# A two-expert layer on one core: expert weights as the stationary operand, tiles of 256 tokens, and separate buffers for the residual's normalisation

**Profiler page.** How to read it: one execution, slowest core, us unless ns; L and a number is a source line. 1 busy time by engine, 2 the same in 40 slices (tenths; PEclk the granted TensorE clock), 3 DMA queues, 4 the chain that set the end, 5 groups by cost and what they waited for, 6 DMA issues and landing times. The chain is left out here.

```text
span 1958.2 us, 35153 instructions
## 1 busy us (share of the span) xinstructions
PE 1762.1 (90%) x10549; PEld 1057.9 (54%) x10550; DVE 1271.6 (65%) x2059; ACT 924.2 (47%) x1480; POOL 1497.0 (76%) x904
## 2 busy tenths in 40 slices
PE   6569999999999999999999999999999958888840
PEld 6435555555555555555555555555555447777730
DVE  6666666666676566666666676666676236666658
ACT  4314554455445445544554454445445425555544
POOL 2048998899899889978997998889878935666643
PEclk9759999999999999999999999999999979999975
DMA  9110000000000000000000000000000023333346
GB/s 268 41 41 5 11 9 12 20 9 6 14 21 11 13 16 11 9 12 19 10 7 14 20 10 15 15 10 11 1 12 1 1 65 110 113 113 110 109 120 185
DMA packets 119907, 78.37 MB, mean 40 GB/s; under 512 B 10954, under 2 KB 113762, under 8 KB 119538
## 3 DMA queue, kind: packets, MB, share of 16 engines
q1 hardware_dynamic: 99760, 50.87, 9.4%
q0 software_dynamic: 8704, 17.91, 2.7%
q10 hardware_dynamic: 11332, 7.97, 1.3%
HBM read 44.37 MB, written 32.09 MB: 39 GB/s over the span
## 5 line engine op out<-in xcount | busy, mean ns | idle before, releaser
L714 POOL TENSOR_TENSOR psum<-psum,probs 128x1024 f32<-128x1024 f32 x384 | 913.5, 2379 | 129.1 <-ACT probs L756 105.3
L813 DVE TENSOR_REDUCE mx<-mxb 128x2 f32<-128x1024 f32 x512 | 621.2, 1213 | 440.6 <-PE mxb L926 440.2
L756 ACT ACTIVATE probs<-st 128x1024 f32<-128x1024 f32 x512 | 497.6, 1024 | 322.5 <-PE st L978 316.7
L992 PE MATMUL ov<-probs,V 128*64 128x512 f32 x2048 | 497.0, 606 | 3.4 <-ACT o_raw L763 3.0
L854 DVE RECIPROCAL rsum<-rsum 128x128 f32<-128x128 f32 x256 | 238.8, 936 | 40.9 <-ACT rsum L769 40.9
L926 PE MATMUL mxb<-kh,qh 64*128 64x512 f32 x1024 | 236.5, 457 | 30.3 <-DVE mx L813 20.3
L992 PEld LDWEIGHTS ov<-probs,V 128*64 128x64 f32 x2048 | 124.7, 136 | 240.4 <-issue 215.2
L1206 POOL DMA_INDIRECT y_scratch<-ys,xs x136 | 132.0, 970 | 123.7 <-DVE ys L1366 98.8
L976 PE MATMUL st<-qh,kh 64*128 64x512 f32 x1024 | 204.9, 396 | 0.0
L976 PE MATMUL st<-qh,kl 64*128 64x512 f32 x1024 | 203.3, 393 | 0.0
L978 PE MATMUL st<-mT,ones_k 64*128 64x512 f32 x1024 | 203.0, 392 | 0.0
(11 more groups left out here) (214 smaller groups left out, 2378.1 us busy)
## 6 DMA issues: line engine op xcount, KB each, us to landing
xs<-slot_scratch SPq DMA_DIRECT2D x136, 64.5 KB, 1.8
r<-y_scratch SPq DMA_DIRECT2D x32, 256.0 KB, 3.3
xin<-in_L_attn_x SPq DMA_DIRECT2D x8, 512.0 KB, 5.4
xn_scratch<-xnorm ACTq DMA_DIRECT2D x8, 512.0 KB, 5.9
xb<-xn_scratch SPq DMA_DIRECT2D x8, 512.0 KB, 5.0
att_scratch<-y SPq DMA_DIRECT2D x8, 512.0 KB, 3.2
yq<-att_scratch SPq DMA_DIRECT2D x16, 256.0 KB
xnq<-xn_scratch SPq DMA_DIRECT2D x16, 256.0 KB
```

Source lines behind the costliest of these rows:

```text
L714: nc.gpsimd.tensor_tensor(psum8[:, u % 2, :], a0, probs[:, (8 * u + kt) % NP, :], ALU.add).then_inc(acc_done, 1)
L756: nc.scalar.activation(probs[:, s % NP, :], st[:, s % 2, :, :], ACT.Exp, scale=SCALE).then_inc(exp_done, 1)
L813: nc.vector.tensor_reduce(mx[:, :, m // 2, m % 2], mxb[:, :, :], AX.X, ALU.max).then_inc(mx_free, 1)
L992: last = pe.matmul(ov[head(j), :], V[:, kt, c0:c0 + DH], probs[:, s % NP, half(j)], start=(kt == 0), stop=(kt == NKT - 1))
```

**Timings so far.**

| | us |
|---|---|
| device time, median of 3 runs (1957.05 to 1960.81) | 1959.16 |
| the profiled execution's own time | 1960.15 |
| its span | 1958.2 |
| end of the first stage's chain on VectorE (its last instruction starts) | 88.67 |
| third stage: first load of slots issued | 1585.82 |
| third stage: `b12` set to zero on GpSimd, before its load | 3.51 |
| fourth stage: first load of expert rows issued | 1891.64 |

**Reference program.**

```python
# x: (8, 1024, 128) f32; 8 experts, DFF 256, each token takes the 2 experts with the largest gate
def _moe(x, Wg, W1, b1, W2, b2, W3, b3):
    ...
    gout = xt @ Wg.T
    topv, topi = jax.lax.top_k(gout, K)
    w = jax.nn.softmax(topv, axis=-1)
    comb = jnp.einsum('tke,tk->te', jax.nn.one_hot(topi, E, dtype=x.dtype), w)
    g = jnp.einsum('th,efh->etf', xt, W1) + b1[:, None, :]
    v = jnp.einsum('th,efh->etf', xt, W2) + b2[:, None, :]
    h = jax.nn.silu(g) * v
    eo = jnp.einsum('etf,ehf->eth', h, W3) + b3[:, None, :]
    out = jnp.einsum('eth,te->th', eo, comb)
...
xn = _layernorm(x, axis=-1)
s = _L0_attn_ref(xn, ...)   # 8-head attention, then (layernorm(y) * gamma + beta + xn) / sqrt(2)
g = _silu(_L0_ffn_ref(xn, ...))   # the experts above
return x + s * g
```

**Patch.** The experts' stage takes 72 tiles of 256 slots instead of 136 of 128. The weights W1 and W2 stay plain FP32 and are the stationary operand: four matmuls of 256 columns give g and v already transposed, so h needs no transpose and no copy, and the biases are added per partition by ScalarE and VectorE instead of by a matmul. ScalarE copies the current expert's 512 weight columns into `w_now` for each tile and adds 1 to the tanh in an operation of its own; the factor 0.5 goes into W3. The split of the weights and tokens in two parts goes. The residual's normalisation takes eight token tiles per group, in `yq`, `yn` and `yg` one after the other, spread over more than one group. The empty slots of each expert are filled by sixteen scatters with one wait at the end instead of eight with a wait each.

```diff
     NE, F = b1.shape
-    NTILE = 2 * NT + NE
+    TT = 2 * P
+    NTILE = NT + NE
     assert NE == 8 and F == 2 * P and NT * NE == HALF
...
+        pad_slots = sb("pad_slots", [P, 2, NE], U32)
+        b1T = sb("b1T", [P, 2, NE])
+        b1T_half = sb("b1T_half", [P, 2, NE])
+        b2T = sb("b2T", [P, 2, NE])
...
-                    nc.scalar.activation(w12_hi[:, e, :], wps[:, e % 2, :], ACT.Copy).then_inc(wt_hid, 1)
+                    nc.scalar.activation(w12[:, e, :], wps[:, e % 2, :], ACT.Copy).then_inc(wt_free, 1)
                     act.wait_ge(w3_done, e + 1)
-                    nc.scalar.activation(w3T_a[:, e, :, :], w3ps[:, 0:F], ACT.Copy).then_inc(w3_free, 1)
+                    nc.scalar.activation(w3T_a[:, e, :, :], w3ps[:, 0:F], ACT.Copy, scale=0.5).then_inc(w3_free, 1)
...
-                    if steps[0] % 2 == 0 and steps[0] // 2 <= NE:
-                        split_expert(steps[0] // 2 - 1)
-
-                def split_expert(e):
-
-                    dve.wait_ge(wt_hid, e + 1)
-                    nc.vector.tensor_tensor(w12_lo[:, e, :], wps[:, e % 2, :], w12_hi[:, e, :].bitcast(F32),
-                                            ALU.subtract).then_inc(wt_free, 1)
...
-                for e in range(NE):
-                    nc.gpsimd.iota(pad_rows[:, D:ROW].bitcast(U32), [[1, 1]], base=DUMMY + e * P,
-                                   channel_multiplier=1).then_inc(pad_ids, 1)
-                    pool.wait_ge(pad_ids, e + 1)
-                    pool.indirect_dma_start(slot_dram[:, :], bass.IndirectOffsetOnAxis(pad_slots[:, e:e + 1], 0),
-                                            pad_rows[:, :], None).then_inc(pads_in, 16)
-                    pool.wait_ge(pads_in, 16 * e + 16)
+                pad_rows = oT[:, 1:NPAIR, :].rearrange("p a s -> p (a s)")[:, 0:2 * NE * ROW].rearrange("p (n r) -> p n r", r=ROW)
+                nc.gpsimd.memset(pad_rows[:, :, 0:D], 0.0).then_inc(pad_ids, 1)
+                nc.gpsimd.iota(pad_rows[:, :, D].bitcast(U32), [[P, 2 * NE]], base=DUMMY, channel_multiplier=1).then_inc(pad_ids, 1)
+                pool.wait_ge(pad_ids, 2)
+                for n in range(2 * NE):
+                    pool.indirect_dma_start(slot_dram[:, :], bass.IndirectOffsetOnAxis(pad_slots[:, n // NE, n % NE:n % NE + 1], 0),
+                                            pad_rows[:, n, :], None).then_inc(pads_in, 16)
+                pool.wait_ge(pads_in, 16 * 2 * NE)
...
+            QC = NT // (NTILE // GROUP - 1)
+            assert QC == 8
...
-                b12 = sb("b12", [P, NE, 2 * F], F32R, c_)
-                ones_r = sb("ones_r", [P, P], F32R, c_)
...
+                yq = sb("yq", [P, QC, D], F32, c_)
+                yn = sb("yn", [P, QC, D], F32, c_)
+                yg = sb("yg", [P, QC, D], F32, c_)
+                xnq = sb("xnq", [P, QC, D], F32, c_)
...
+                xs = sb("xs", [P, RING, 2, ROW], F32, c_)
+                xsT = sb("xsT", [P, 2, TT], F32, c_)
+                w_now = sb("w_now", [P, 2, 2 * F], F32, c_)
+                th = sb("th", [P, 2, 2, TT], F32, c_)
+                th1 = sb("th1", [P, 2, 2, TT], F32, c_)
+                gated = sb("gated", [P, 2, 2, TT], F32, c_)
+                hT = sb("hT", [P, 2, 2, TT], F32, c_)
+                ys = sb("ys", [P, RING, 2, D], F32, c_)
                 xtp = ps("xtp", [P, 2, HALF], ctx=c_)
-                gv = ps("gv", [P, 2, 2 * F], ctx=c_)
-                hTp = ps("hTp", [P, 2, HALF], ctx=c_)
+                gp = ps("gp", [P, 2, 2, TT], ctx=c_)
+                vp = ps("vp", [P, 2, 2, TT], ctx=c_)
...
                     def after(J, k):
 
-                        if k == 5 and not (isinstance(J, int) and J == 0):
-                            sp.wait_ge(q_free, J)
-                            sp.dma_start(yq[:, :, :], span(att_flat, (J - 1) * QT, QT)).then_inc(q_in, 16)
-                            sp.dma_start(xnq[:, :, :], span(xn_flat, (J - 1) * QT, QT)).then_inc(q_in, 16)
-                            sp.dma_start(span(xres, (J - 1) * QT, QT), span(x_flat, (J - 1) * QT, QT)).then_inc(x_in, 16)
+                        if k == 4 and not (isinstance(J, int) and J == 0):
+                            if not (isinstance(J, int) and J == 1):
+                                sp.wait_ge(q_free, J)
+                            sp.dma_start(xnq[:, :, :], span(xn_flat, (J - 1) * QC, QC)).then_inc(xn_in, 16)
+                            sp.dma_start(span(xres, (J - 1) * QC, QC), span(x_flat, (J - 1) * QC, QC)).then_inc(x_in, 16)
+                        if k == 5 and not (isinstance(J, int) and J == NTILE // RING - 1):
+                            if not (isinstance(J, int) and J == 0):
+                                sp.wait_ge(q_normed, J)
+                            sp.dma_start(yq[:, :, :], span(att_flat, J * QC, QC)).then_inc(q_in, 16)
...
                         pool.sem_inc(turns, 1)
-                        pool.indirect_dma_start(y_dram[:, :], bass.IndirectOffsetOnAxis(xs[:, k, D:ROW].bitcast(U32), 0),
-                                                ys[:, k, :], None).then_inc(ys_out[k], 16)
+                        for r in range(2):
+                            pool.indirect_dma_start(y_dram[:, :], bass.IndirectOffsetOnAxis(xs[:, k, r, D:ROW].bitcast(U32), 0),
+                                                    ys[:, k, r, :], None).then_inc(ys_out[k], 16)
...
+                        if k == 5:
+                            pool.wait_ge(q_normed, J + 1)
+                            pool.wait_ge(q_free, J + 1)
+                            nc.gpsimd.tensor_tensor(yg[:, :, :], yn[:, :, :], gamma_rows[:, :].unsqueeze(1)
+                                                    .broadcast_to([P, QC, D]), ALU.mult).then_inc(q_affine, 1)
+                        if k == 6:
+                            pool.wait_ge(q_affine, J * 2 + 1)
+                            nc.gpsimd.tensor_tensor(yg[:, :, :], yg[:, :, :], beta_rows[:, :].unsqueeze(1)
+                                                    .broadcast_to([P, QC, D]), ALU.add).then_inc(q_affine, 1)
...
+                    def up(j, k):
+
+                        pe.wait_ge(x_copied, j + 1)
+                        pe.wait_ge(w_copied, j + 1)
                         if at_least(j, 2):
+                            pe.wait_ge(hT_done, j - 1)
+                        for o, first_f, sign in ((gp, 0, g_up), (vp, 2, v_up)):
+                            for f in range(2):
+                                cols = slice((first_f + f) * P, (first_f + f + 1) * P)
+                                last = pe.matmul(o[:, k % 2, f, :], w_now[:, k % 2, cols], xsT[:, k % 2, :], start=True, stop=True)
+                            last.then_inc(sign, 1)
 
                     def down(j, k, e):
-                        pe.wait_ge(hT_copied, j + 1)
+                        pe.wait_ge(hT_done, j + 1)
                         if at_least(j, 2):
                             pe.wait_ge(ys_ready, j - 1)
-                        for g in range(2):
-                            last = pe.matmul(yp[:, k % 2, 0:D], hT[:, k % 2, g * P:(g + 1) * P], w3T[:, bass.ds(e, 1), g, :],
-                                             start=(g == 0), stop=(g == 1))
+                        for r in range(2):
+                            for f in range(2):
+                                last = pe.matmul(yp[:, k % 2, r * D:(r + 1) * D], hT[:, k % 2, f, r * P:(r + 1) * P],
+                                                 w3T[:, bass.ds(e, 1), f, :], start=(f == 0), stop=(f == 1))
                         last.then_inc(down_done, 1)
...
+                    now = {}
+
+                    def copy_x(j, k):
                         act.wait_ge(x_transposed, j + 1)
                         if at_least(j, 2):
+                            act.wait_ge(v_up, j - 1)
+                        nc.scalar.activation(xsT[:, k % 2, :], xtp[:, k % 2, 0:TT], ACT.Copy).then_inc(x_copied, 1)
+
+                    def copy_w(j, k, e):
+
+                        if at_least(j, 2):
+                            act.wait_ge(v_up, j - 1)
+                        nc.scalar.activation(w_now[:, k % 2, :], w12[:, bass.ds(e, 1), :].rearrange("p o f -> p (o f)"), ACT.Copy
+                                             ).then_inc(w_copied, 1)
+
+                    def half_tanh(j, k, e):
+
+                        act.wait_ge(g_up, j + 1)
+                        for f in range(2):
+                            last = nc.scalar.activation(th[:, k % 2, f, :], gp[:, k % 2, f, :], ACT.Tanh, scale=0.5,
+                                                        bias=b1T_half[:, f, bass.ds(e, 1)])
+                        last.then_inc(tanh_half, 1)
+                        act.wait_ge(tanh_half, j + 1)
                         if at_least(j, 2):
                             act.wait_ge(gated_done, j - 1)
```

(99 more changed lines are left out.)

145 lines of the change are left out of this document (34 added, 111 removed).

**After the run.** New time over old: 0.9869, so faster.

The changed kernel takes 1933.86 us (1932.24 to 1934.52, 4 runs) beside 1959.53 us before: a ratio of 0.9869, 95% interval 0.9852 to 0.9886, 26 us faster. The profiled execution took 1934.26 us, span 1932.5.

What follows compares the result with a forecast made beforehand. The prediction took TensorE, with waits for VectorE through buffers two deep, to bound the experts' stage. It summed 1959 - 23 (stage) - 5 (splits) - 4 (`b12`) + 1 (last tile) to about 1928 us, 1903 to 1954 in 8 of 10 cases.

Steps and rivals of the forecast that it cites:

- What bounds the kernel before: Experts' stage before the change: TensorE is busiest, yet also waits for VectorE through buffers two deep; 2.10 us per tile.
- TensorE's work per new tile: Experts' stage, per tile of 256: 1.9 us for g and v, 1.2 down products, 0.3 token transposes; 3.4 us.
- Few waits remain: Experts' stage: other engines lie under TensorE, the h transpose and two hand-overs per tile go, so little waiting is left.
- the pitch of 3.65 us: Experts' stage: time taken per new tile, 72 tiles, 263 us in all, 23 us less than before.
- The terms beside the stage: Outside the expert tiles: weight splits about 5 us less, `b12` zeroing 3 to 4 less, last tile 1 more, pads about even.
- The weight splits: First stage: eight operations of 0.69 us leave VectorE's chain, about 5 us less.
- The zeroing of `b12`: Set-up: clearing this buffer ahead of the biases' load goes, 3 to 4 us less.
- The larger last tile: End of the experts' stage: the bigger final tile gives 1 us back.
- The filling of the pads: Set-up of empty slots: about even, sixteen scatters without waits for eight with them.
- The other side: Experts' stage: FP32 cost proportional to columns, and ScalarE or GpSimd waits every tile; pitch 4.5 us, 1989 us; slower 0.09.

**Why the prediction was right in its total and wrong in how it got there.**

The prediction was 1928 us, 31 us less, in a range of 1903 to 1954; the time was 1933.86 us, 26 us less. It put 23 us of that in the experts' stage, where 21.6 came.

**The main cause of the gain** is the experts' stage: from the first product to the last output it went from 286.1 to 264.5 us, 21.6 of the 25.7 us between the two profiled spans, although it goes through 18,432 slots instead of 17,408. The new form changes three things there. TensorE's work per 256 slots falls from 2 x 1.70 to 2.84 us; eight buffers hold twice the tokens; and the matmuls wait less inside a tile, 2.0 us for VectorE from 1600 to 1890 us where it was 19.4.

The first two were run on the old kernel. Taking one matmul's 0.23 us off each tile of 128 changed nothing (ratio 0.9997, 0.9988 to 1.0007). Sixteen buffers for rows and outputs in place of eight, as many tokens in flight as the new tiles have, gave 0.991 (0.9887 to 0.9932). Both together gave 0.984 (0.9811 to 0.9864). So there lighter work on TensorE paid only once enough tokens were in flight.

That the same holds inside the changed kernel is inferred, and the shares are not separated there. Four extra transposes put 0.43 of the saved 0.56 us per tile back and lengthened its stage, from the first to the last output, by 7.3 us. How the rest divides between the tokens in flight and the shorter waits inside a tile was not shown: the run with four buffers of 256 took 2614.38 us, but at a clock near the lower level and with no tile's work left to cover a buffer's trip.

**What bounds the kernel before.** The prediction said TensorE, with waits for VectorE through buffers two deep, and left the row buffers out. The matmuls did wait 19.4 us for VectorE. But the round trip of the eight row buffers was a limit beside it: less work on TensorE raised the waits for row loads from 15.8 to 41.9 us (matmuls and weight loads together; 6.1 to 18.2 for the matmuls), and doubled buffers took them to 1.6 us and 17.3 us off the stage. With them a group of eight tiles still took 15.7 us, 2.1 more than TensorE's own 13.6, and the matmuls waited 11.2 us for VectorE. So this step was incomplete: the row buffers did hold the old tiles, and the waits for rows were there to read. What the remaining waits for VectorE cost was not tried.

**TensorE's work per new tile.** It was put at 3.4 us and is 2.84: 1.73 for g and v (1.9 foreseen), 0.89 for the down product (1.2), 0.22 for the transposes (0.3). The old row's 0.151 us for a half of the down product was its busy time over its count; back to back it takes 0.11. The products of g and v came nearest, each instruction of 256 columns at 0.22 us for the 0.24 that one pass of 512 columns takes in the old kernel: a whole matmul of 256 FP32 columns, two instructions, takes 0.43 us at the granted clock of 1.00 (2.4 GHz). The Trainium skill, page "FP8 and Floating Point Precision", section "TensorE Precision Notes", says that true FP32 goes through the array in four passes; four times 256 columns at 2.4 GHz are 0.427 us, and by that rule the trace agrees.

**"Few waits remain."** Inside a tile this was so, as the 2.0 us for VectorE show. Once per group it failed, and that hid the step before it. Seven of the nine groups of eight tiles waited for the load of `yq`, which SyncE issues behind the slot load of the sixth tile: ScalarE 41.1 us in all, and the middle groups took 29.6 us where eight tiles of TensorE's work are 22.7. With that load issued three tiles earlier, and nothing else changed, the kernel took 1900.14 us beside 1954.4 (0.9722), and the wait was zero. So the pitch of 3.65 us was near the measured one (252.4 us over 71 tiles is 3.55) because a tile cheaper by 0.56 us was held up by 0.71 us where 0.25 had been allowed: two errors cancelled, which was luck. Four extra transposes per tile, 0.43 us, lengthened an unheld group by 3.5 us and the held ones by 1.1.

**The separate buffers.** With the normalisation put back in place in `yq`, the stage was 4.4 us longer (256.8 against 252.4) and the ratio 0.9907 (0.9883 to 0.9931) instead of 0.9869 (0.9852 to 0.9886), intervals that touch. With the load as late as it is, spreading the normalisation over more than one group was at most a small part of the gain.

**The terms beside the stage.** The weight splits were to give 5 us; the first stage ends 7.7 us earlier: 5.2 in the stretch with the splits, 1.2 in the table of the tiles' experts, which has 72 entries instead of 136, and 1.3 because VectorE starts on the gate earlier. Attention, however, which jitters by 2 us a batch, took 3.3 us more. The zeroing of `b12` was to give 3 to 4 us, and the way to the first product is 3.1 us shorter. The larger last tile was to cost 1 us; the way from the last output to the fourth stage grew by 4.7, because GpSimd scatters at 1.26 us each and started five scatters after the last output began, where it had been two. The filling of the pads was even, as foreseen: 24.3 us before, 23.7 after, from the first memset or index to the first copy of slots.

**The other side.** The prediction named a way to a slower kernel of 1989 us: FP32 instructions that cost in proportion to their columns, and waits in every tile. The first came true: 128 columns take 0.11 us and 256 take 0.22. It did no harm, because that way started from 0.151 us for 128 and so came to 0.30 for 256. The second did not come true; the waits that did come were one per group.

**What to carry to other kernels.**

Before crediting an engine's work, count the buffers between the load and the store that frees them, less those that the pipeline holds ahead and behind: if the round trip is longer than the tiles left in between, less work on the busiest engine only turns into waits for loads, and more buffers, or more tokens in each, come first. A load in an in-order queue inherits the waits of everything issued ahead of it; when tiles get faster, look again at which of those waits it stands behind. A forecast that fits in total should still be checked term by term, since here a cheaper tile and an unforeseen wait made up for each other.

**What the runs showed of the hardware beyond that.**

A wait on another engine cost TensorE more than its own length. Windows of the changed kernel around one held group boundary (columns: window, its length, busy time of PE, PEld, VectorE, ScalarE, GpSimd, then the granted clock, the DMA share and GB/s):

```profile
1675.00:1683.00 8.00, 8.00 (x51) 7.38 (x51) 5.87 (x15) 6.83 (x15) 6.39 (x6) 1.00 0.49 135
1683.00:1690.00 7.00, 3.57 (x23) 2.94 (x21) 2.42 (x6) 1.16 (x4) 6.09 (x5) 1.00 0.70 204
1690.00:1694.00 4.00, 3.21 (x8) 2.68 (x9) 1.45 (x4) 3.97 (x11) 1.92 (x2) 0.57 0.40 115
1694.00:1700.00 6.00, 6.00 (x40) 5.56 (x40) 5.33 (x12) 5.94 (x15) 3.07 (x3) 1.00 0.15 44
```

After TensorE had been busy for 3.57 of 7 us the granted clock stood at 0.57, near the lower of its two levels, for the next 4 us, and the four instructions of g took 2.05 us instead of 1.03. From 1610 to 1840 us the mean clock was 0.91; with `yq` loaded early it was 0.99 from 1610 to 1810 us. So part of what the early load gave back is clock, and how much was not measured apart. The Trainium skill, page "TensorE: Matmul & The Clock Gate", section "HAM oscillation — how this bites in real kernels", describes a kernel that waits for DMA in every turn and starts each turn at the low clock; the trace agrees, once per group.

SyncE issued the load that waits for a scatter 1.42 us after the scatter instruction's end where GpSimd did nothing behind it (1807.71 to 1809.13 us in the run with four buffers of 256). The Trainium skill, page "DMA: Bandwidth & Descriptors", section "Anatomy of one DMA — SWDGE (gpsimd) path", puts the fixed cost of such a DMA at about 2 us, most of it the receipt of the write; the trace is of that order. In the held group above the time from the scatter's end to SyncE's next load was 3.79 us (1680.25 to 1684.04), with a 2.38 us GpSimd operation begun at once and two loads of 512 KB issued by SyncE around the same time (at 1679.62 and 1680.19).

Two other runs tell the two apart. First the changed kernel without the normalisation, so with the loads and no GpSimd operation, then the one with the normalisation in place, with the operation at once and no such loads:

```profile
1685.26 0.96 POOL L1196 DMA_INDIRECT y_scratch<-ys,xs  x1 [0.31 <-issue]
1685.39 0.37 SPq L1184 DMA_DIRECT2D xnq<-xn_scratch  x1
1685.96 0.43 SPq L1185 DMA_DIRECT2D xres<-in_L_attn_x  x1
1689.75 2.24 SPq L1177 DMA_DIRECT2D xs<-slot_scratch  x2
```

```profile
1664.08 0.96 POOL L1194 DMA_INDIRECT y_scratch<-ys,xs  x1 [0.30 <-issue]
1665.06 2.39 POOL L1201 TENSOR_TENSOR yq<-yq,gamma_rows 128x1024 f32<-128x1024 f32 x1
1666.46 5.21 SPq L1175 DMA_DIRECT2D xs<-slot_scratch  x2
```

From the scatter's end to the load that waits for it: 3.53 us with the loads alone, 1.42 us with the operation alone. So here it is the two large loads, and not GpSimd's operation, that hold the scatter's landing back, and with it the slot load and the load of `yq` that wait behind it.
